# Attention messages in a graph network: six rows per pair of groups instead of five are fetched by one-hot matmuls

### Which function is being tuned?

```python
xs = (h @ Ws).reshape(N, H, C)
alpha_s, alpha_d = jnp.sum(xs * a_s, -1), jnp.sum(xd * a_d, -1)
e = jax.nn.leaky_relu(alpha_s[src] + alpha_d[dst], 0.2)
emax = jax.ops.segment_max(e, dst, num_segments=N)
ex = jnp.exp(e - emax[dst])
denom = jax.ops.segment_sum(ex, dst, num_segments=N)
msg = xs[src] * (ex / (denom[dst] + EPS))[:, :, None]
out = jax.ops.segment_sum(msg, dst, num_segments=N).reshape(N, H * C) + bias
```

### What was edited?

TensorE now fetches steps 11, 12 and 13 of every group, so six rows per pair in place of five, and GpSimd gathers 11 steps of every group. The one-hots are 768 columns wide. ScalarE makes six tiles of each half, in two separate areas, and VectorE the other 13. In the first half of the tiles TensorE goes row by row (all tiles of a chunk for one row, then the next row), in the second tile by tile as before.

```diff
 BT = 5
 HOT_S = 9
 GAT_LOGITS = 2
-PAIR_ROWS = 5
+PAIR_ROWS = 6
 HALVES = [range(0, 13), range(13, 25)]
-HOT_A = 5
+HOT_A = 6
+CHUNKS = [range(0, 6), range(6, 13), range(13, 25)]
 BANKS = 7
 ROWS_SLOTS = 2
...
     def __init__(self, number, kind, lane, before):
         self.number, self.kind = number, kind
         self.steps = 7 if kind == PNA else 14
-        self.by_pe = {GAT: 2, PNA: 0}[kind]
+        self.by_pe = {GAT: PAIR_ROWS // 2, PNA: 0}[kind]
         self.by_dma = self.steps - self.by_pe
         self.pairs = kind == PNA
         self.groups = lane // self.steps
...
     def dma_steps(self, s):
-        return self.by_dma - s % 2
+        return self.by_dma - (s % 2 if self.pairs else 0)
     def updated(self, rnd, s):
...
         rows_d = {w: nc.dram_tensor(f"rows{w}", (EP, w), F32).ap() for w in {p.state_w for p in passes}}
         start_ad_d = nc.dram_tensor("start_ad", (EP + NN, H), F32).ap()
         pe_src_d = nc.dram_tensor("pe_src_d", (LANE // 14 * 2 * P,), F16).ap()
-        odd_src_d = nc.dram_tensor("odd_src_d", (LANE // 28 * P,), F16).ap()
+        third_src_d = nc.dram_tensor("third_src_d", (LANE // 14 * P,), F16).ap()
         edge_d = nc.dram_tensor("edge_d", (nC, 3 * G), F16).ap()
         A_d = nc.dram_tensor("A_d", (DUMP + STEPS, P, QW), F32).ap()
...
         dlast = lane_e
         PS = LANE // 14 * 2
-        PO = LANE // 28
+        PO = LANE // 14
         pe_src = bn[:].rearrange("p k d -> p (k d)")[0:PS, 0:P // 2].bitcast(F16)
-        odd_src = bn[:].rearrange("p k d -> p (k d)")[0:PO, P // 2:P].bitcast(F16)
+        third_src = bn[:].rearrange("p k d -> p (k d)")[0:PO, P // 2:P].bitcast(F16)
         reds = [sm[:].rearrange("p a t h -> p (a t h)")[:, 0:DENSE_T * W], lane_x[:].rearrange("p a w -> p (a w)")]
         upto = lane_s[:].rearrange("p a w -> p (a w)")
         since = Z[:]
...
         PW = PAIR_ROWS * P
         GAP = GMAX + ROWS_SLOTS * passes[0].steps * passes[0].state_w
-        hot_a = hT[:].rearrange("f t n -> f (t n)").bitcast(BF16).rearrange("p (t e) -> p t e", e=PW)
-        hot_b = words(ROOT, 10 * PW // 2).bitcast(BF16).rearrange("p (t e) -> p t e", e=PW)
-        hot_c = words(GAP, 5 * PW // 2).bitcast(BF16).rearrange("p (t e) -> p t e", e=PW)
-        assert ROOT + 10 * PW // 2 <= BIGW and GAP + 5 * PW // 2 <= SIDE
+        places = []
+        for at in (hT[:].rearrange("f t n -> f (t n)"), words(GAP, SIDE - GAP), words(ROOT, BIGW - ROOT)):
+            n = at.shape[1] // (PW // 2)
+            places.append(at[:, 0:n * PW // 2].bitcast(BF16).rearrange("p (t e) -> p t e", e=PW))
         tiles_a = [h[0:HOT_A] for h in HALVES]
         tiles_v = [h[HOT_A:] for h in HALVES]
+        hot_a = [place[:, 0:HOT_A, :] for place in places[0:2]]
         hot_of = {}
-        for n, t in enumerate([*tiles_a[0], *tiles_a[1]]):
-            hot_of[t] = hot_a[:, n, :]
+        for h in range(2):
+            for n, t in enumerate(tiles_a[h]):
+                hot_of[t] = hot_a[h][:, n, :]
+        free = [place[:, n, :] for z, place in enumerate(places) for n in range(HOT_A if z < 2 else 0, place.shape[1])]
         for n, t in enumerate([*tiles_v[0], *tiles_v[1]]):
-            hot_of[t] = hot_b[:, n, :] if n < 10 else hot_c[:, n - 10, :]
+            hot_of[t] = free[n]
         is_src = hT[:].rearrange("f t n -> f (t n)").bitcast(BF16).rearrange("p (t e) -> p t e", t=NT)
...
                 load_counts(0, b)
             sp.wait_ge(pe_src_rdy, 1)
             sp.dma_start(pe_src_d.rearrange("(k p) -> k p", p=P), pe_src).then_inc(pe_src_out, 16)
-            sp.dma_start(odd_src_d.rearrange("(k p) -> k p", p=P), odd_src).then_inc(pe_src_out, 16)
+            sp.dma_start(third_src_d.rearrange("(k p) -> k p", p=P), third_src).then_inc(pe_src_out, 16)
             sp.wait_ge(pe_src_out, 32)
             for p in passes:
...
                     to, z = src_bc[:, q % 2, :], q % 2
                     act.dma_start(to[:, 0:4 * P], pe_src_d[4 * P * q:4 * P * (q + 1)].partition_broadcast(P)
                                   ).then_inc(src_bc_in[z], 16)
-                    act.dma_start(to[:, 4 * P:5 * P], odd_src_d[P * q:P * (q + 1)].partition_broadcast(P)
+                    act.dma_start(to[:, 4 * P:6 * P], third_src_d[2 * P * q:2 * P * (q + 1)].partition_broadcast(P)
                                   ).then_inc(src_bc_in[z], 16)
                 def own_hots(q, h):
...
                                                    bias=node_c[:, t:t + 1], scale=-1.0)
                     ins.then_inc(distant, 1)
                     act.wait_ge(distant, p.halves0 + 2 * q + h + 1)
-                    at = hot_a[:, HOT_A * h:HOT_A * (h + 1), :]
-                    nc.scalar.activation(at, at, ACT.Relu, bias=1.0, scale=-1.0).then_inc(is_src_rdy, 1)
+                    nc.scalar.activation(hot_a[h], hot_a[h], ACT.Relu, bias=1.0, scale=-1.0).then_inc(is_src_rdy, 1)
                 def pair_hots(q):
...
                     w = GATW + H
                     for h in range(2):
-                        pe.wait_ge(is_src_rdy, p.halves0 + 2 * q + h + 1)
-                        for t in HALVES[h]:
-                            if t == tiles_v[h][0]:
-                                pe.wait_ge(is_src_v_rdy, p.halves0 + 2 * q + h + 1)
-                            for i in range(PAIR_ROWS):
+                        ready = p.halves0 + 2 * q + h + 1
+                        pe.wait_ge(is_src_rdy, ready)
+                        for chunk in CHUNKS[0:2] if h == 0 else CHUNKS[2:]:
+                            rows_first = h == 0
+                            for i, t in ([(i, t) for i in range(PAIR_ROWS) for t in chunk] if rows_first else
+                                         [(i, t) for t in chunk for i in range(PAIR_ROWS)]):
                                 j = PAIR_ROWS * q + i
+                                if t == tiles_v[h][0] and i == 0:
+                                    pe.wait_ge(is_src_v_rdy, ready)
                                 if t == 0 and j >= BANKS:
                                     pe.wait_ge(fetched_rdy, p.fetched0 + j - BANKS + 1)
                                 ins = nc.tensor.matmul(psF[j % BANKS][:, 0:3 * w].rearrange("p (c w) -> p c w", c=3),
...
                 link(v.tensor_scalar(node_c[:], node_id[:], -float(MID), None, ALU.add))
                 v.tensor_scalar(lane_x[:, 0, 0:PS].rearrange("p (g k) -> p g k", k=2),
                                 src_i[:].rearrange("p (g n) -> p g n", n=14)[:, :, 12:14], -float(MID), None, ALU.add)
-                v.tensor_scalar(lane_x[:, 1, 0:PO], src_i[:].rearrange("p (g n) -> p g n", n=28)[:, :, 25], -float(MID),
+                v.tensor_scalar(lane_x[:, 1, 0:PO], src_i[:].rearrange("p (g n) -> p g n", n=14)[:, :, 11], -float(MID),
                                 None, ALU.add).then_inc(pe_cols, 1)
                 dve.wait_ge(dst_in, 64)
...
                 v.tensor_copy(dfirst_i[:], dst_i[:, 0:1]).then_inc(lanes_rdy, 1)
                 dve.wait_ge(lanes_rdy, 1)
                 dve.wait_ge(pe_src_ps, 1)
-                v.tensor_copy(odd_src, psS[0:PO, P:2 * P])
+                v.tensor_copy(third_src, psS[0:PO, P:2 * P])
                 v.tensor_copy(pe_src, psS[0:PS, 0:P]).then_inc(pe_src_rdy, 1)
                 dve.wait_ge(dl_ps, 1)
...
                         q = rnd * (SLOTS // 2) + s // 2
                         dve.wait_ge(fetched, p.halves0 + 2 * q + 2)
-                        for i, (z, k) in enumerate(((s, 12), (s, 13), (s + 1, 12), (s + 1, 13), (s + 1, 11))):
+                        for i, (z, k) in enumerate(((s, 12), (s, 13), (s + 1, 12), (s + 1, 13), (s, 11), (s + 1, 11))):
                             v.reduce_sum(gathered_rows(p, z)[:, k, 0:GATW + H],
                                          psF[(PAIR_ROWS * q + i) % BANKS][:, 0:3 * (GATW + H)].rearrange(
                                              "p (c w) -> p w c", c=3), mybir.AxisListType.X).then_inc(fetched_rdy, 1)
```

### What does the profiler show before the change?

One profiled execution on the slowest core, in us unless ns is written; L12 is line 12 of the kernel. 1 busy time (PEld: TensorE's weight loads), 2 busy tenths in 40 slices (PEclk: granted clock), 3 DMA queues, 4 the chain that ended last, 5 costly groups with the idle time before them and its releaser, 6 DMA issues.

```text
span 6746.7 us, 62493 instructions
## 1 busy us (share of the span) xinstructions
PE 3556.2 (53%) x16066; PEld 1807.0 (27%) x16066; DVE 4111.0 (61%) x11203; ACT 2546.2 (38%) x6130; POOL 3034.5 (45%) x3056
## 2 busy tenths in 40 slices
PE   4555766655455455545543665455433233323799
PEld 1111343222222222222222332222221111111444
DVE  8999866555555555555555655555566776776511
ACT  5666033332232233223322332233226666665110
POOL 3444035544544554454445554544425665565000
PEclk9999877777777677777776777777766666666899
DMA  3333613322222232222222332222215665556166
GB/s 137 129 129 130 249 43 91 94 85 79 83 87 79 65 92 86 79 83 87 80 80 71 90 90 79 84 86 79 81 50 196 226 225 222 218 218 223 65 218 239
DMA packets 321404, 814.15 MB, mean 121 GB/s; under 512 B 80482, under 2 KB 237646, under 8 KB 306258
## 3 DMA queue, kind: packets, MB, share of 16 engines
q1 hardware_dynamic: 201186, 594.04, 22.8%
q0 software_dynamic: 92336, 200.10, 12.5%
q10 hardware_dynamic: 27584, 16.53, 1.0%
HBM read 349.01 MB, written 461.41 MB: 120 GB/s over the span
## 4 chain that ended last, share of the span: by engine, by line
DVE 31%; another core or an unknown queue 22%; PE 14%; issue 11%; ACT 11%; DMA 1%; POOL 0%; SPq 0%; ACTq 0%; DVEq 0%; POOLq 0%
DVE big L1623 9%; DVE big L1539 5%; PE psT L948 5%; DVE big L1613 4%; ACT hT L807 3%; DVE big L1563 2%; PE psY L1075 2%; PE psT L1075 2%; PE psY L1125 1%; PE psY L1155 1%; PE psL L1075 1%; PE psZ L1075 1%; PE psS L1075 1%; ACT psT L846 1%
## 5 line engine op out<-in xcount | busy, mean ns | idle before, releaser
L631 POOL DMA_INDIRECT big<-table,src_win x2660 | 2566.0, 965 | 2375.2 <-DVE big L1623 1024.1
L823 ACT ACTIVATE psH<-d_b 128x60 f32<-128x60 f32 x168 | 37.7, 224 | 2271.4 <-DVE d_b L1605 1927.2
L1623 DVE SCALAR_TENSOR_TENSOR big<-big,keep_win 128x132 f32<-128x132 f32 x2184 | 778.9, 357 | 125.4 <-DVE big L1623 42.8
L1097 PE MATMUL psS<-big,hT 128*128 128x384 bf16 x1400 | 352.3, 430 | 790.5 <-remote 471.6
L794 ACT ACTIVATE hT<-src_bc,node_c 128x640 bf16<-128x640 f16 x840 | 621.5, 815 | 299.2 <-remote 202.2
L1075 PE MATMUL psT<-big,hT 128*128 128x408 bf16 x1200 | 386.8, 385 | 452.2 <-DVE big L1563 370.7
L1075 PE MATMUL psY<-big,hT 128*128 128x408 bf16 x1200 | 385.2, 385 | 385.1 <-DVE big L1563 362.5
L1075 PE MATMUL psT<-big 128*128 128x408 bf16 x1800 | 497.6, 341 | 73.7 <-DVE big L1539 41.5
L1075 PE MATMUL psY<-big 128*128 128x408 bf16 x1800 | 499.4, 341 | 34.2 <-issue 34.2
L799 ACT ACTIVATE hT<-hT 128x3200 bf16<-128x3200 bf16 x168 | 482.2, 2870 | 5.3
L590 POOL TENSOR_SCALAR big<-big 128x400 bf16<-128x400 f16 x198 | 278.0, 1404 | 369.6 <-PE psL L1007 173.1
(11 more groups left out here) (347 smaller groups left out, 7221.6 us busy)
## 6 DMA issues: line engine op xcount, KB each, us to landing
rows<-big SPq DMA_DIRECT2D x112, 1792.0 KB
rows<-big SPq DMA_DIRECT2D x168, 952.0 KB
big<-A_d SPq DMA_DIRECT2D x18, 6400.0 KB, 19.3
A_d<-big SPq DMA_DIRECT2D x396, 200.0 KB, 1.9
big<-table,src_win POOLq DMA_INDIRECT x2660
src_bc<-pe_src_d ACTq DMA_DIRECT2D x84, 128.0 KB
table<-big SPq DMA_DIRECT2D x15, 350.0 KB
big<-A_d SPq DMA_DIRECT2D x3, 1600.0 KB, 7.0
```

Source lines behind the costliest of these rows:

```text
L631: pool.indirect_dma_start(out=rows[:, k, 0:p.table_w], out_offset=None, in_=table, in_offset=bass.IndirectOffsetOnAxis(ap=src_win[:, s, k: ...
L1097: ins = nc.tensor.matmul(psS[:, 0:3 * D].rearrange("p (c w) -> p c w", c=3), is_src[:, t, 0:P], table_s[:, t, :, 0:D], start=(n == 0), sto ...
L1623: v.scalar_tensor_tensor(state[:, k, 0:GATW], prev[k][:, 0:GATW], kw[:, 0, k:k + 1], rows[:, k, 0:GATW], ALU.mult, ALU.add).then_inc(chain ...
```

### What were the times without the change?

| | |
|---|---|
| measured, median of 3 | 6754.57 us (lowest 6750.64) |
| the profiled execution | 6748.49 us, span 6746.7 us |
| busy: TensorE, VectorE, ScalarE, GpSimd | 53%, 61%, 38%, 45% |
| granted TensorE clock, mean | 0.774 |
| stretch 3102 to 3148 us, inside the second attention pass: clock, VectorE busy | 0.74, 25.33 of 46 us |

### What was predicted before the run?

It took a closed loop of GpSimd, VectorE and ScalarE to bound 63 of the 84 attention pairs. About +125 us there and +40 us in the 21 others led to 6915 us, range 6720 to 7060 us.

### Faster or slower?

The edit cost 2.6% of the run time.

The changed kernel takes 6957.08 us (median of 10 runs, 6944.69 to 6965.36) against 6796.45 us (median of 10, nine of them from 6749.81 to 6808.18 and one of 11446.6) of the kernel before on the same chips. The ratio is 1.0258, with a 95% interval from 1.0231 to 1.0286: slower. The profiled execution took 6951.24 us, with a span of 6949.4 us, 202.7 us more than the 6746.7 us of the profile before. Between the medians it is 160.6 us: the profiled execution of the kernel before (6748.49 us) was shorter than all ten, and where the 48 us up to their median lie, no trace shows.

A forecast was written before the change was run, and what follows sets the result against it.

The forecast's parts named there:

- the steady pair: 63 of the 84 attention pairs, 45.5 us each as a closed loop; forecast +1.95 us a pair, about +125 us.
- that ring: Attention pairs: GpSimd's 23 gathers, VectorE's reductions and logits, ScalarE's exponential, one-hots and index copy, then GpSimd's restart 0.95 us later.
- One more reduction: VectorE in the looped attention pairs: one added reduction, starts 0.49 us apart, counted as +0.5 us a pair.
- ScalarE's wider one-hots and its sixth tile: ScalarE before the index copy: Squares from 3.7 to 5.2 us, Relu from 2870 ns to 4.1 us; +2.7 us a pair.
- one gather less: GpSimd in the looped attention pairs: one gather leaves the loop, -1.25 us a pair.
- strongest way to a faster kernel: GpSimd's restart hangs on VectorE's update, not ScalarE's copy: loop 0.75 us shorter, kernel near 6700 us; over 2% faster: 0.12.
- TensorE's 25 additional matmuls in the loop: TensorE in looped attention pairs: 150 matmuls instead of 125, roughly 4.5 us vanishing in its 22 us of idle time.
- The early pairs: 21 attention pairs early in a pass, 36 to 43 us, ending with TensorE: perhaps 2 us each net, +40 us.
- the sum: Forecast total for the attention passes: about +125 us from 63 looped pairs and +40 us from 21 others.
- The unexplained idle time: VectorE idle 18.9 us in looped pairs, until some 3 us after the last gather's issue; a doubt: it could move.

### Why was the prediction right?

- **The main cause.** Over half of the loss, 105.9 of the 202.7 us between the two profiles, comes from the steady pair, a ring in which each engine releases the next: it went from 45.5 to 47.1 us. The forecast had that ring: GpSimd's gathers, then VectorE's reductions and logits, then ScalarE's exponential and one-hots, then ScalarE's index copy that releases the next gathers. The measured one is the same. One more reduction put 0.48 us into it, ScalarE's wider one-hots and its sixth tile 2.53 us, and one gather less took 1.41 us out: +1.6 us, against the forecast +1.95 us. Over the 65 steady distances between pairs this is 105.9 us, where the forecast had 63 pairs and +125 us. With 22 of the 25 additional matmuls of a pair left out the steady pair stayed at 47.3 us; with four tiles of each half on ScalarE instead of six as well, it fell to 44.2 us. With 22 gathers in place of 23 and nothing else changed, that of the kernel before fell from 45.5 to 44.1 us. So ScalarE's one-hots and the gathers are shown by runs to be in the ring; the 0.48 us of the reduction is read from the timelines alone.
- **ScalarE's copy releases GpSimd.** The profile of the kernel before named VectorE's update as the releaser of GpSimd, and the forecast's strongest way to a faster kernel hung on that. The end of VectorE's update and the end of ScalarE's copy were 0.3 us apart there. In the changed kernel VectorE's sums were done at 3158.4 us, and GpSimd restarted at 3161.64 us, 0.94 us after the end of the copy, as before.
- **The sizes.** The Relu over 4608 columns was estimated at 4.1 us and took 4.04; the six Squares at 5.2 us and took 5.07; the gather at 1.25 us (the distance of two issues) and it is worth 1.41 us, as the wait behind the last one got a little shorter too.
- **TensorE's 25 additional matmuls in the loop.** They were forecast to vanish in 22 us of idle time. In the steady pair they cost nothing: without 22 of them it stayed at 47.3 us. The reason was too generous, though. In the timelines TensorE falls from a matmul every 0.17 us to one a microsecond or slower once GpSimd has issued gathers for some 13 us. Before, the pair's matmuls were done 10.6 us after the restart of GpSimd, so there was about 2 us of room and not 22; the added 4.3 us fit only because ScalarE's longer work delays the gathers as well, and the changed kernel's matmuls are done 12.0 us after the restart. With that delay taken back (four tiles of each half on ScalarE, all 150 matmuls) the pairs spread from 44.4 to 49.2 us and waited mostly for TensorE. With 23 matmuls a pair added to the kernel before, its pairs spread from 45.4 to 48.6 us, and it was 1.2% slower.
- **The early pairs: the step that missed.** The forecast counted 21 pairs early in a pass, of 36 to 43 us, and gave them 2 us each for the additional matmuls, +40 us. There were 13 such distances, of 35.9 to 48.0 us (the last distance of a pass, of 27.9 us, is of a third kind), and they went from 41.7 to 46.8 us in the mean, +65.4 us, because the changed kernel enters the ring at once. So the count was too high and the price too low. The short pairs are another order of the same events, in which ScalarE's one-hots run beside VectorE's reductions. The kernel before with ScalarE's Relu done twice kept that order to the end of each pass, with pairs of about 43.2 us, and was 1.8% faster. What makes a pass leave that order stays open. Cutting the sixth row short brought 13 short distances back in two of three passes, but one gather less removed nearly all of them from the kernel before without any additional matmul.
- **Left out of the sum.** The way into the first pair, the last pair of a pass and what lies between the passes grew by 31.4 us together (22.2 and 9.2 us); the forecast had no term for them. The steady pairs cost 19 us less than forecast, the early pairs 25 us more, and these 31.4 us come on top, so that the profiles show +202.7 us where the sum had +165 us. That the medians of the two kernels differ by 160.6 us, so near to 165, is chance: the forecast started from 6754.57 us, and the kernel before had a median of 6796.45 us when the two were compared.
- **The unexplained idle time.** It was named as a doubt and did move, by 1.5 us. It is tied to the gathers: with four of them left out a pair lost 5.34 us. The semaphore events of the trace before put the increment that VectorE waits for at 3124.28 us, though the matmul that carries it was recorded at 3102.25 us. The last gather was issued from 3119.67 to 3120.62 us, and its last recorded completion event stands at 3122.08 us, 2.4 us behind the start of the issue; the increment follows 2.2 us later. In the changed kernel the same two events are at 3143.42 and 3145.61 us, again 2.2 us apart. So the lag of 3.7 us behind the issue is the transfer for 1.5 us, and what makes up the rest stays open. The Trainium skill (page "DMA: Bandwidth & Descriptors", section "Anatomy of one DMA — SWDGE (gpsimd) path") gives a fixed part of about 2.0 us for one DMA that GpSimd issues; by its order the trace agrees, with 2.4 us from the start of the issue to the completion.

### What carries over to other kernels?

In a pipeline whose engines release each other in a ring, add up the ring and not the busy shares: work that is shifted from the engine that looks busy to one that looks idle can lie squarely in the ring, as ScalarE's 2.5 us did for a gather of 1.4 us. Read where an engine's idle time can be used, too: TensorE had 22 us idle, and only about the first 2 us of it could take matmuls at full rate, since the rest lay late in a batch of gathers. And where a ring can run in two orders, an added cost may make it faster, so a dose tests a term only if the order is seen to stay the same.

### What did the runs show of the hardware that was not expected?

- While GpSimd issues a long batch of indirect DMAs, TensorE becomes slow some 13 to 15 us after the start of the batch and stays so until 3 to 5 us after its last issue: it issued 16 matmuls in 18 us, against 53 in 10 us. In the first 12 us it ran at 0.17 us a matmul. VectorE's running sums, each waiting for the one before, started 0.7 to 1.4 us apart instead of 0.39 us in most pairs of the kernel with the second Relu and in some early pairs of the kernel before, but not always: at 1157.51 us of the kernel before they kept 0.39 us while TensorE was slow, and with the index copy moved ahead ScalarE's six Squares and its Relu took their usual 5.06 and 4.04 us in TensorE's slow stretch.
- The increment of a matmul can arrive 22 us late, and it comes some 2.2 us after the last gather has landed (3122.08 and 3124.28 us before, 3143.42 and 3145.61 us after; with 18 gathers it was 1.6 us in the median). Before, that matmul was recorded only 10.4 us into the batch, where TensorE still ran at its full rate.
- What is shared there, and what the delay depends on, no run here shows. The DMA engines' load is not the measure of it: their busy share in TensorE's slow stretch was 0.50 early in the kernel before, but 0.26 with the second Relu (3099 to 3116 us), less than the 0.41 in the 15 us ahead of it.
- The granted TensorE clock was 1.00 (2.4 GHz) in the stretch from 1138 to 1148 us, and 0.55 in the slow stretch that followed, mostly the lower level of 1.2 GHz; it was 0.84 in the 10 us after that. The low clock followed the sparse matmuls and doesn't explain them, since a matmul took about 0.5 us and TensorE idled up to 1.75 us between two.
